# VectorE takes all of the last channel's exponentials, with a four-step polynomial, and units have 15 steps

**Profile.** The page is one execution under the profiler, slowest core; times in us unless marked ns, Lnnn a source line. Parts: engine busy times, 40 slices in busy tenths (PEclk is TensorE's granted clock), DMA queues, the critical chain, the costliest instruction groups (busy, mean ns, idle before and its releaser), DMA issues.

```text
span 3551.8 us, 46177 instructions
## 1 busy us (share of the span) xinstructions
PE 2555.1 (72%) x19575; PEld 743.4 (21%) x19575; DVE 2886.4 (81%) x2957; ACT 3420.0 (96%) x635; POOL 162.5 (5%) x391
## 2 busy tenths in 40 slices
PE   4667777777777766676677777777777777777763
PEld 1112222222221211121122222222222222222222
DVE  6787877788887788787788788888888889888757
ACT  5999999999999999999999999999999999999971
POOL 0000000000000000000000000000000000000011
PEclk7998999999999999999989898998989898989886
DMA  1000000000000000000000000000000000000001
GB/s 48 1 1 1 1 1 1 1 1 1 1 1 1 1 1 1 1 14 1 1 3 1 4 2 4 2 4 1 2 4 2 4 2 1 4 2 4 2 24 33
DMA packets 19170, 15.99 MB, mean 5 GB/s; under 512 B 4178, under 2 KB 16867, under 8 KB 18723
## 3 DMA queue, kind: packets, MB, share of 16 engines
q1 hardware_dynamic: 18130, 12.54, 1.2%
q10 hardware_dynamic: 720, 0.34, 0.0%
q0 software_dynamic: 128, 0.26, 0.0%
HBM read 7.76 MB, written 5.37 MB: 4 GB/s over the span
## 4 chain that ended last, share of the span: by engine, by line
ACT 58%; issue 30%; ACTq 4%; DVE 3%; PE 1%; DMA 0%; POOL 0%; SPq 0%; POOLq 0%; DVEq 0%
ACT probs L639 56%; ACTq L630 4%; ACT probs_last L635 2%; PE psum L1235 1%; ACTq L638 0%; DVE x_p L709 0%; DVE m_pad L808 0%; ACT probs L656 0%; DVE probs L1143 0%; DVE probs L881 0%; SPq L460 0%; PE psum L757 0%; DVE x_p L719 0%; DVE x_p L726 0%; DMA s_t<-in_L_ffn_eb_dram 0%
## 5 line engine op out<-in xcount | busy, mean ns | idle before, releaser
L639 ACT ACTIVATE probs<-s_t 128x8192 f32<-128x8192 f32 x480 | 3329.7, 7081 | 5.1 <-PE psum L1235 3.5
L1235 PE MATMUL psum<-probs,v_pad 128*27 128x512 f32 x15360 | 2019.8, 673 | 750.9 <-ACT probs L639 744.8
L1235 PEld LDWEIGHTS psum<-probs,v_pad 128*27 128x27 f32 x15360 | 484.6, 116 | 2060.0 <-issue 1115.4
L709 DVE SCALAR_TENSOR_TENSOR x_p<-x_p,x_y 128x2048 f32<-128x2048 f32 x288 | 658.8, 2287 | 5.3
L1407 DVE RECIPROCAL r_z<-psum 128x48 f32<-128x48 f32 x192 | 81.0, 422 | 344.6 <-PE psum L1219 343.3
L829 DVE COPY s_t<-psum 128x2048 f32<-128x2048 f32 x126 | 287.7, 2283 | 13.6 <-PE psum L787 13.5
L808 DVE TENSOR_REDUCE m_pad<-psum 128x4 f32<-128x2048 f32 x128 | 292.5, 2287 | 1.6 <-PE psum L767 0.2
L1444 DVE COPY o_sb<-psum 128x512 f32<-128x512 f32 x192 | 132.4, 689 | 135.1 <-PE psum L1235 132.5
L714 DVE SCALAR_TENSOR_TENSOR x_y<-s_t,c_last,x_2k 128x2048 f32<-128x2048 f32 x96 | 226.1, 2355 | 3.4
L726 DVE SCALAR_TENSOR_TENSOR x_p<-x_p,x_2k 128x2048 f32<-128x2048 f32 x96 | 220.0, 2292 | 3.3
L719 DVE SCALAR_TENSOR_TENSOR x_p<-x_y 128x2048 f32<-128x2048 f32 x96 | 219.3, 2284 | 0.0
(11 more groups left out here) (249 smaller groups left out, 1135.5 us busy)
## 6 DMA issues: line engine op xcount, KB each, us to landing
x_next_dram<-x_p SPq DMA_DIRECT2D x1, 1024.0 KB, 3.8
x_group<-x_next_dram SPq DMA_DIRECT2D x1, 1024.0 KB, 4.8
loop_memory<-in_L_attn_x_dram SPq DMA_DIRECT2D x8, 128.0 KB, 2.1
x_dram<-loop_memory SPq DMA_DIRECT2D x8, 128.0 KB, 1.8
out_dram<-loop_memory SPq DMA_DIRECT2D x8, 128.0 KB, 1.8
x_dram<-probs SPq DMA_DIRECT2D x2, 512.0 KB, 3.2
out_dram<-probs SPq DMA_DIRECT2D x2, 512.0 KB, 3.6
s_t<-in_L_ffn_ew_dram SPq DMA_DIRECT2D x3, 256.0 KB
```

The source lines that it names most:

```text
L639: nc.scalar.activation(probs[:, (p + w) % 2, :], s_t[:, p, :], ACT.Exp, scale=scales[w % 2]).then_inc(s["exp_done"], 1)
L709: link(nc.vector.scalar_tensor_tensor(out=x_p[:], in0=x_p[:], scalar=c, in1=x_y[:], op0=ALU.add, op1=ALU.mult))
L1235: last = nc.tensor.matmul(products_of(wg)[L * b:L * b + SLOTS * A, :], v_pad[:, p, b * T + kt, c0:c0 + SLOTS * A], probs[:, (p + w) % 2, a ...
```

**Timings so far.**

| | before |
|---|---|
| median of 3 runs (lowest, highest) | 3554.88 us (3550.82, 3557.02) |
| profiled execution: own time, span | 3554.09 us, 3551.8 us |
| busy ACT, DVE, PE | 3420.0 (96%), 2886.4 (81%), 2555.1 us (72%) |
| ScalarE, L639: 128x8192 | 480 times, mean 7081 ns |
| score products L767 and L787 | 8 times 4 matmuls in a unit, about 0.50 us for four |
| VectorE, L714, one of a piece | mean 2354 ns |
| VectorE, splitting of rows: L689 (3 in a unit), L692 (3) | 420 to 427 ns and 484 ns on average |
| mean granted TensorE clock | 0.904 |

**Reference program.**

```python
def wl_step(acc, wl):
    cpm, iw = wl                      # cos(phase), weight: one per head and channel, one per channel
    m = cpm[None, :, None, None]
    scores = jnp.einsum('bhqd,bhkd->bhqk', Q * m, K * m) * SCALE
    scores = scores * jnp.cos(KERR * scores * scores)
    attn = jax.nn.softmax(scores, axis=-1)
    out = jnp.einsum('bhqk,bhkd->bhqd', attn, V)
    return (acc + out * iw, None)
```

**Modification.**

- ScalarE has 15 steps in a unit, all of 8192 columns; `probs_last` and its instruction are gone.
- VectorE does four pieces of the last channel. A piece has eight operations in place of eight others: the polynomial is built by squaring, one of its five passes of `scalar_tensor_tensor` becomes an added constant (`tensor_scalar`), and the 32 operations of a unit are dealt out over 15 steps.
- The score products read the plain 32-bit rows `q_t`, `k_t` (8 or 9 rows in place of 24 or 26); `in_parts`, the copy of the column of maxima, and the rows' set-up ahead of the loop are gone.
- Copying out, transposing and weighing of the last groups move by a step or two, some into the next unit; the last unit has its own table of steps. The products' two PSUM banks alternate over all units. `ff` stages move by up to three steps.

```diff
-DVE_KT = 3
-PIECES = DVE_KT
+WA = W - 1
+PIECES = T
-PIECE_STEPS = {0: (0, 0, 1), 2: (0, 1, 2), 3: (0, 2, 4), 4: (0, 4, 5),
-               6: (1, 0, 1), 7: (1, 1, 3), 8: (1, 3, 4), 9: (1, 4, 5),
-               11: (2, 0, 1), 12: (2, 1, 3), 13: (2, 3, 5)}
-PRODUCT_STEPS = {6: 0, 11: 1, 15: 2}
-TURN_STEPS = {0: (1, 4), 1: (1, 5), 4: (0, 0), 7: (0, 1), 10: (0, 2), 13: (0, 3)}
+PIECE_STEPS = {0: (0, 2), 1: (2, 5), 2: (5, 6), 3: (6, 8), 4: (8, 9), 5: (9, 11), 6: (11, 14), 7: (14, 16), 8: (16, 18),
+               9: (18, 21), 10: (21, 22), 11: (22, 23), 12: (23, 26), 13: (26, 29), 14: (29, 32)}
+PRODUCT_STEPS = {5: 0, 9: 1, 13: 2, WA + 1: 3}
+COPY_STEPS = {2: 0, 5: 1, 8: 2, 11: 3, 14: 4, WA + 1: 5}
+TURN_STEPS = {4: 0, 7: 1, 10: 2, 13: 3, WA: 4, WA + 2: 5}
...
-                            for w in range(W):
+                            for w in range(WA):
...
-                                if w == W - 1:
-                                    nc.scalar.activation(probs_last[:], s_t[:, p, DVE_KT * NB * S:], ACT.Exp, bias=ln_k[:, 0:1],
-                                                         scale=scales[w % 2]).then_inc(s["exp_done"], 1)
-                                    continue
-                                act.wait_ge(s["pv_done"], u * W + (w + 2 if w > 1 else w + 1))
+                                act.wait_ge(s["pv_done"], u * WA + (w + 2))
...
-            def horner(c):
-                link(nc.vector.scalar_tensor_tensor(out=x_p[:], in0=x_p[:], scalar=c, in1=x_y[:], op0=ALU.add, op1=ALU.mult))
...
+            if op == 3:
+                dve.wait_ge(s["piece_used"], piece + 1)
+                nc.vector.scalar_tensor_tensor(out=x_p[:], in0=x_y[:], scalar=EXP2_A, in1=x_y[:], op0=ALU.add, op1=ALU.mult) \
+                    .then_inc(s["piece_chain"], 1)
+            if op == 4:
+                dve.wait_ge(s["piece_chain"], base + 3)
+                nc.vector.tensor_scalar(x_y[:], x_y[:], EXP2_V, None, ALU.add)
+            if op == 5:
+                nc.vector.scalar_tensor_tensor(out=x_p[:], in0=x_p[:], scalar=EXP2_S, in1=x_p[:], op0=ALU.add, op1=ALU.mult) \
+                    .then_inc(s["piece_chain"], 1)
+            if op == 6:
+                dve.wait_ge(s["piece_chain"], base + 4)
+                nc.vector.scalar_tensor_tensor(out=x_p[:], in0=x_p[:], scalar=EXP2_Q, in1=x_y[:], op0=ALU.add, op1=ALU.mult) \
+                    .then_inc(s["piece_chain"], 1)
+            if op == 7:
+                dve.wait_ge(s["piece_chain"], base + 5)
+                nc.vector.scalar_tensor_tensor(out=x_p[:], in0=x_p[:], scalar=EXP2_D, in1=x_2k[:], op0=ALU.add, op1=ALU.mult) \
+                    .then_inc(s["piece_ready"], 1)
...
-                    last = nc.tensor.matmul(banks(qt)[:, b, :], q_s[L * b:L * b + R_S, qt * P:(qt + 1) * P],
-                                            k_s[L * b:L * b + R_S, :], start=True, stop=True)
+                    last = nc.tensor.matmul(banks(qt)[:, b, :], q_t[L * b:L * b + D, qt * P:(qt + 1) * P],
+                                            k_t[L * b:L * b + D, :], start=True, stop=True)
...
-                in_parts(link, ((0, q_t, q_s), (1, k_t, k_s)), s["qkv_ready"])
...
-                in_parts(link, ((0, q_t, q_s),), s["qa_ready"])
```

More of the change, by code:

```diff
@@ L40 @@
 W_GROUPS = [(0, 3), (3, 3), (6, 3), (9, 3), (12, 3), (15, 1)]
-DVE_KT = 3
+WA = W - 1
 X_COLS = NB * S
-PIECES = DVE_KT
+PIECES = T
 LOG2_E = float(np.log2(np.e))
 LOWEST_Y = -126.0
[L48 to L52, removed]
-PIECE_STEPS = {0: (0, 0, 1), 2: (0, 1, 2), 3: (0, 2, 4), 4: (0, 4, 5),
-               6: (1, 0, 1), 7: (1, 1, 3), 8: (1, 3, 4), 9: (1, 4, 5),
-               11: (2, 0, 1), 12: (2, 1, 3), 13: (2, 3, 5)}
-PRODUCT_STEPS = {6: 0, 11: 1, 15: 2}
-TURN_STEPS = {0: (1, 4), 1: (1, 5), 4: (0, 0), 7: (0, 1), 10: (0, 2), 13: (0, 3)}
+EXP2_A, EXP2_S, EXP2_Q, EXP2_V, EXP2_D = (1.2068494796143518, 28.58770553111555, 353.9273245574775,
+                                          4.874036037051856, -971.8423292959362)
+PIECE_OPS = 8
+PIECE_LINKS = 5
+PIECE_STEPS = {0: (0, 2), 1: (2, 5), 2: (5, 6), 3: (6, 8), 4: (8, 9), 5: (9, 11), 6: (11, 14), 7: (14, 16), 8: (16, 18),
[3 more added lines that the diff above has]
+TURN_STEPS = {4: 0, 7: 1, 10: 2, 13: 3, WA: 4, WA + 2: 5}
+LAST_PIECE_STEPS = {0: (0, 3), 1: (3, 6), 2: (6, 8), 3: (8, 11), 4: (11, 14), 5: (14, 16), 6: (16, 19), 7: (19, 22),
+                    8: (22, 24), 9: (24, 27), 10: (27, 30), 11: (30, 32)}
+LAST_PRODUCT_STEPS = {4: 0, 7: 1, 10: 2, 12: 3}
+LAST_COPY_STEPS = {2: 0, 5: 1, 8: 2, 11: 3, 12: 4, 14: 5}
+LAST_TURN_STEPS = {4: 0, 7: 1, 10: 2, 12: 3, 13: 4, WA: 5}
 NWG = len(W_GROUPS)
+GROUP_AT = [0, 1, 2, 3, 4, 5]
+LAST_GROUP_AT = [0, 1, 2, 3, 5, 4]
 FIRST_OF = {w0: g for g, (w0, n) in enumerate(W_GROUPS)}
@@ L64, with steps_of, due @@
 SLOT_OF = {w: w - w0 for w0, n in W_GROUPS for w in range(w0, w0 + n)}
[L68 to L71, removed]
+def steps_of(u, usual, last):
+    return last if u == UNITS - 1 else usual
+def due(u, w, usual, last):
+    now = [(v, steps_of(v, usual, last).get(w + (u - v) * WA)) for v in (u - 1, u) if 0 <= v < UNITS]
+    return [(v, what) for v, what in now if what is not None]
+R_M = D
+R_AUG = D + 1
 A = D + 1
@@ L85 @@
 MOE_DONE = 7
-FF_STEPS = {12: 1, 13: 2, 14: 2.5, 15: 3, 16: 4, 23: 5, 25: 5.5, 26: 5.7, 28: 6, 30: 7, 31: 7.5}
+FF_STEPS = {12: 1, 13: 2, 14: 2.5, 15: 3, 16: 4, 20: 5, 22: 5.5, 25: 5.7, 27: 6, 28: 7, 29: 7.5}
 NORMS = 3
-FF_EXP_STEP = 20
+FF_EXP_STEP = 18
 def postln_kernel(nc, a):
@@ L485, in stage @@
                 h = n % H
-                for part in range(3):
-                    m = 2 if part else 3
-                    nc.gpsimd.tensor_copy(w_head[:, p, 0:m, part * D:(part + 1) * D], w_qkv[:, 0:m, bass.ds(h * D, D)])
+                nc.gpsimd.tensor_copy(w_head[:, p, :, 0:D], w_qkv[:, :, bass.ds(h * D, D)])
                 if done is s["c_staged"]:
@@ L535, in _ @@
                         pool.wait_ge(s["ffw_loaded"], 16 * 13)
-                        pool.wait_ge(s["comb_done"], H)
                     with pool.Fori(g * H // 2, (g + 1) * H // 2) as i:
                         for half in range(2):
-                            pool.wait_ge(s["exp_done"], (i * 2 + half) * W + 1)
+                            pool.wait_ge(s["exp_done"], (i * 2 + half) * WA + 1)
                             stage(i * 2 + half + 1, 1 - half)
@@ L684, in _ @@
             scale_tiles(tail.xb, tail.y, range(HALF, TAIL_CHUNKS), "y2_act")
[L686 to L698, removed]
@@ L730, in piece_pe, with piece_dve @@
-        def piece_pe(pe, piece, u, p):
-            pe.wait_ge(s["piece_ready"], u * PIECES + (piece + 2))
-            if piece == 0:
+        def piece_dve(dve, n, op, u, p, h):
+            piece, base = u * PIECES + n, (u * PIECES + n) * PIECE_LINKS
+            scores = s_t[:, p, n * X_COLS:(n + 1) * X_COLS]
+            scale = c2_last[:, h:h + 1]
+            if op == 0:
+                dve.wait_ge(s["piece_ready"], piece + 1)
+                nc.vector.tensor_scalar(x_n, scores, scale, LOWEST_Y, ALU.mult, ALU.max).then_inc(s["piece_chain"], 1)
+            if op == 1:
+                dve.wait_ge(s["piece_chain"], base + 1)
+                nc.vector.scalar_tensor_tensor(out=x_y[:], in0=scores, scalar=scale, in1=x_n, op0=ALU.mult, op1=ALU.subtract) \
+                    .then_inc(s["piece_chain"], 1)
+            if op == 2:
+                dve.wait_ge(s["piece_chain"], base + 2)
+                nc.vector.tensor_scalar(x_n, x_n, 127.0, 128.0, ALU.add, ALU.mult)
+            if op == 3:
[11 more added lines that the diff above has]
+                nc.vector.scalar_tensor_tensor(out=x_p[:], in0=x_p[:], scalar=EXP2_Q, in1=x_y[:], op0=ALU.add, op1=ALU.mult) \
+                    .then_inc(s["piece_chain"], 1)
+            if op == 7:
+                dve.wait_ge(s["piece_chain"], base + 5)
+                nc.vector.scalar_tensor_tensor(out=x_p[:], in0=x_p[:], scalar=EXP2_D, in1=x_2k[:], op0=ALU.add, op1=ALU.mult) \
+                    .then_inc(s["piece_ready"], 1)
@@ L735, in piece_pe @@
+        def piece_pe(pe, n, u):
+            pe.wait_ge(s["piece_ready"], u * PIECES + (n + 2))
+            if n == 0:
                 pe.wait_ge(s["o_copied"], u * NWG + 2)
             for b in range(NB):
-                last = nc.tensor.matmul(products_of(NWG - 1)[L * b:L * b + SLOTS * A, :], v_pad[:, p, b * T + piece, VPAD:VPAD + SLOTS * A],
-                                        x_p[:, b * S:(b + 1) * S], start=(piece == 0), stop=False)
+                last = nc.tensor.matmul(products_of(u, NWG - 1)[L * b:L * b + SLOTS * A, :],
+                                        v_pad[:, u % 2, b * T + n, VPAD:VPAD + SLOTS * A],
+                                        x_p[:, b * S:(b + 1) * S], start=(n == 0), stop=(n == PIECES - 1))
@@ L1209, in _, with turn_products @@
             with pe.If(fast == 1):
+                def turn_products(v, at):
+                    n1 = v * NWG + (at + 1)
```

(143 more changed lines are left out.)

111 lines of the change are left out of this document (19 added, 92 removed).

**Predicted.** ScalarE was taken to bound the loop: 3554.9 us less 66 us (short exponentials) and 4 us (first unit's preparation) gave a floor of 3485 us; with 10 us allowed for stalls, the forecast was 3495 us, range 3478 to 3540 us.

**After the run.** Run time went down by 1.8%.

| | before | after |
|---|---|---|
| median | 3555.08 us (4 runs) | 3490.32 us (4 runs, 3487.47 to 3496.01) |
| ratio, 95% interval | | 0.982 (0.9807 to 0.9832) |
| span of the profiled execution | 3551.8 us | 3485.2 us |
| first full exponential starts | 51.95 us | 49.51 us |
| the loop's last exponential ends | 3441.07 us | 3378.63 us |

The account below looks back on a forecast made before the run.

Parts of the forecast that it names:

- ScalarE bounds the loop, so the short exponential's time is won: Loop: ScalarE is busy throughout, TensorE and VectorE run in its shadow; a unit falls from 105.7 to 103.7 us.
- Its size, 66 us: Loop, ScalarE: the short exponential's 2.07 us go from each of 32 units, 66 us, all on the path.
- The preparation of the first unit: Ahead of the loop: the splitting passes leave, which no ScalarE step hides; estimated gain 4 us.
- VectorE's net gain in busy time, 6.6 us a unit: Loop, VectorE: 11.7 us more for four pieces, 5.1 us back from row splitting; 90% and 94% busy.
- The constant: VectorE's piece: the added constant priced like the other 128x2048 tensor_scalar, 1.28 us; a piece costs 14.8 us.
- The splitting: VectorE in each unit: dropping the row splitting and a small copy returns 5.1 us.
- VectorE's waits shrink as it fills: Loop: much of VectorE's idle time is waiting because it is ahead, so it should shrink.
- a rival in which VectorE keeps three quarters of its idle time: Loop: program order binds VectorE's waits; units of about 107.5 and 108.5 us, about 3630 us; chance of slower 0.10.
- 10 us for stalls of ScalarE, waiting for a buffer: Second half: some steps too full, TensorE waits, then ScalarE for a buffer; 0.6 us a unit, 10 us in all.
- TensorE fits: Second half: TensorE is 76% busy; 32-bit score products may double their 4 us a unit, and that fits.

**Why the prediction was right.**

The kernel's loop has 32 units; in each, ScalarE took 15 full exponentials of 8192 columns and a short one of 2048, and the change hands the short one to VectorE. The forecast was 3495 us, and 3490.3 us were measured. Its mechanism was right, but several terms were mis-sized and one was left out. The gains named were about 7 us too large together (66 us against 60.8 us, 4 us against 2.4 us); the end left out and the stalls put too high are about 13 us the other way (4.1 us, and 10 us against 0.8 us). That the sum came within 5 us is in part luck.

- **ScalarE bounds the loop, so the short exponential's time is won: right.** ScalarE was busy in 1000.00 of 1000 us in the first half, before and after, and in 600.00 and 599.64 of 600 us in the second. With one short exponential put back in each unit and all else left as changed, the time went from 3490.3 to 3542.1 us. This instruction is the main cause of the gain of 64.8 us: 60.0 us of the 66.6 us of the two profiled spans are in the loop, and 32 x 1.90 us are 60.8 us.
- **Its size, 66 us: too large.** The forecast subtracted the instruction's own length, 2.07 us. Neighbouring exponentials overlap: the next one started 1.90 us after it. Start to start is the price, 60.8 us.
- **The preparation of the first unit, estimated 4 us with no row behind it: 1 to 2.4 us.** The first full exponential started at 49.51 us instead of 51.95 us. In the other four kernels without the splitting it started at 50.41 to 51.02 us, so 2.4 us is the most that was seen. With nothing but the splitting of the rows taken out of the kernel before, the time fell by 3.2 us, with the first exponential 1.35 us earlier and the loop 2.9 us shorter.
- **The end was left out.** The stretch behind the last exponential fell from 110.7 to 106.6 us; after it ScalarE waited 9.3 us instead of 15.9 us for the next stage, with the last unit's own table of steps. In all six kernels with that table this wait was 7.5 to 11.2 us, in the two without it 15.9 and 16.1 us, while the whole stretch lay between 104.5 and 110.8 us with it and at 110.7 and 114.6 us without. So that wait did shrink, and 4 us for the whole stretch are rough. No run tests that table alone.
- **VectorE's net gain in busy time, 6.6 us a unit: 5.7 us.** Its busy time in the whole trace rose from 2886.4 to 3068.6 us, 182.2 us in 32 units; in the two stretches that the forecast went by, a unit came to 91.9 and 95.0 us, not 93 and 97 us. The constant took 1.23 us, not 1.28. The splitting was worth 4.6 to 4.7 us of busy time and not 5.1 us (148.3 us in 32 units where it was put back, 151.1 us where it was taken out of the kernel before), as the forecast added up durations of instructions that overlap a little.
- **VectorE's waits shrink as it fills: right.** Its two largest kinds of wait went from 476 to 213 us. The forecast had named a rival in which VectorE keeps three quarters of its idle time and the kernel takes 3630 us. It kept 12.1 of 19.1 us a unit in the first half and 9.0 of 15.2 us in the second, about six tenths, but a unit came to 104.0 us and not to the rival's 107.5 and 108.5 us.
- **10 us for stalls of ScalarE, waiting for a buffer: too much for this kernel, and the wrong wait.** Its waits in the loop are 3.4 us before the eight small exponentials of the layer's rest, and none for a buffer; the kernel before had 3.5 us of waits there, and the loop shrank by 0.8 us less than the short exponentials were worth. And VectorE's busy share did not order the runs. With the splitting of the rows put back into the changed kernel (VectorE 96% busy in the second half) it took 3491.4 us; with the old polynomial put back (94%) 3504.4 us. In the timelines the polynomial's extra microsecond lies just before an addition that ScalarE needs at once, and the splitting behind it; no run moved either. Undoing both gave 3532.4 us, so the change's two savings on VectorE, no splitting and the shorter polynomial, bring 42 us of the 65 us together, though each is worth about 1 and 14 us alone. With neither of them, handing the short exponential to VectorE won only 21.8 us.
- **TensorE fits: right.** The forecast let the score products double from 4 us a unit; they went from 0.50 to 1.14 us for four products, from 4.1 to 9.3 us a unit, and TensorE from 76% to 79% busy in the second half, with no wait of ScalarE on it in the loop. The granted clock hardly moved (0.904 to 0.913).

**What to carry to other kernels.**

Price an instruction that leaves the bounding engine by the distance between the starts of its neighbours, not by its length. Work that moves to a second engine is nearly free while that engine still waits for others, here up to 97% busy in the half without the layer's rest. In the other half the cost did not follow the busy share: it showed mostly at one hand-over to the bounding engine, and at 94% busy it was 14 us. So look for the places where the helper finishes just in time. That added work is better kept behind them in its program order is what the timelines suggest; no run tried it.

**What the runs showed of the hardware that was not expected.**

- **Three of GpSimd's tiny instructions became seven to eleven times longer beside VectorE's passes.** They took 0.20 us each before, and 1.79, 2.17 and 1.48 us on average after. Before, VectorE had nothing large to do after it had handed over the statistics; now the next passes of the piece follow. GpSimd before, and after:

```profile
2913.92 0.20 POOL L500 TENSOR_TENSOR loop_memory<-loop_memory 128x2 f32<-128x2 f32 x1 [95.46 <-DVE loop_memory L881]
```

```profile
2856.15 2.17 POOL L504 TENSOR_TENSOR loop_memory<-loop_memory 128x2 f32<-128x2 f32 x1 [88.06 <-DVE loop_memory L861]
...
2858.42 2.24 POOL L506 TENSOR_TENSOR loop_memory<-loop_memory 128x2 f32<-128x2 f32 x1
2860.74 2.25 POOL L508 TENSOR_TENSOR loop_memory<-loop_memory 128x2 f32<-128x2 f32 x1
```

  VectorE's passes meanwhile, in the same trace:

```profile
2855.99 2.27 DVE L710 SCALAR_TENSOR_TENSOR x_p<-x_p 128x2048 f32<-128x2048 f32 x1
2858.29 2.31 DVE L714 SCALAR_TENSOR_TENSOR x_p<-x_p,x_y 128x2048 f32<-128x2048 f32 x1
2860.64 2.29 DVE L718 SCALAR_TENSOR_TENSOR x_p<-x_p,x_2k 128x2048 f32<-128x2048 f32 x1
```

  Each of the three ends within 0.2 us of the end of a VectorE pass. GpSimd's busy time rose from 162.5 to 257.6 us. The Trainium skill ("SBUF — State Buffer", section "Who interferes with whom") states that a VectorE instruction with two inputs in SBUF contends with a GpSimd instruction that reads SBUF, and that the shared pair of ports is an exclusive lock. The trace agrees: the three passes have two such inputs each, and each began 0.10 to 0.16 us before the GpSimd instruction that ended with it. VectorE's wait for GpSimd in this part stayed near 1.4 us a time, so it seems to have cost little; but this wait stands ahead of the very addition that ScalarE needs just in time, and no run shows what the contention costs there.
- **A short exponential with a bias column took 2.05 us on average, one without it 1.89 us**, and 1.90 against 1.80 us from start to start. The second difference is the bias column's price. Of the first, 0.06 us also appear in the full exponentials, which have the same operands in both kernels (7.08 us on average before, 7.02 us with the short one put back) and the same 6.92 us from start to start.
- **Plain 32-bit products of 8 rows took 1.14 us for eight matmuls, the fp32r products of 24 rows 0.50 us for four**, beside steps in which ScalarE's products took 3.64 us in either kernel: twice the instructions took a little more than twice the time. Rows and type changed together, so what fewer rows are worth alone is not shown.
